# Head transposes and the output projection in the bank of the transposed outputs

**Trace summary.** The page is one execution under the profiler, slowest core; times in us unless marked ns, Lnnn a source line. Parts: engine busy times, 40 slices in busy tenths (PEclk is TensorE's granted clock), DMA queues, the critical chain, the costliest instruction groups (busy, mean ns, idle before and its releaser), DMA issues. The chain is left out here.

```text
span 898.5 us, 23651 instructions
## 1 busy us (share of the span) xinstructions
PE 720.4 (80%) x9473; PEld 384.4 (43%) x9473; DVE 708.2 (79%) x1027; ACT 533.7 (59%) x806; POOL 464.9 (52%) x1195
## 2 busy tenths in 40 slices
PE   3796824999999999965777887764799999999994
PEld 2585611344444444432344444444244444444442
DVE  5679926898999999834799999983888888888861
ACT  2565420777777777844455555551377777777782
POOL 2235662676667666731344444441376656665671
PEclk9999965799999999986889888886589999999996
DMA  6023352122121222000021111112222111111103
GB/s 187 36 100 113 115 185 87 57 57 57 57 57 56 57 57 57 21 2 25 1 87 56 69 70 71 70 71 101 60 57 56 56 57 56 57 57 55 53 10 93
DMA packets 62652, 59.50 MB, mean 66 GB/s; under 512 B 10160, under 2 KB 57808, under 8 KB 62544
## 3 DMA queue, kind: packets, MB, share of 16 engines
q1 hardware_dynamic: 61680, 56.95, 20.0%
q10 hardware_dynamic: 864, 1.05, 0.5%
HBM read 29.92 MB, written 27.26 MB: 64 GB/s over the span
## 5 line engine op out<-in xcount | busy, mean ns | idle before, releaser
L937 DVE TENSOR_REDUCE a_nmax<-a_ring 128x2 f32<-128x1024 f32 (+3 forms) x448 | 393.3, 910 | 50.9 <-PE a_ring L820 45.4
L1016 ACT ACTIVATE a_probs<-a_ring 128x1024 f32<-128x1024 f32 x320 | 325.9, 1022 | 104.2 <-PE a_ring L837 101.3
L1111 POOL TENSOR_SCALAR_AFFINE_SELECT a_probs<-a_probs 128x256 f32<-128x256 f32 (+1 forms) x448 | 190.8, 440 | 128.2 <-ACT a_probs L1016 127.4
L853 PE MATMUL a_ps_o<-a_probs,a_vh 128*25 128x256 f32 (+2 forms) x2560 | 189.4, 388 | 0.0
L808 PE MATMUL a_ring<-kh,qm 48*64 48x512 bf16 (+3 forms) x2048 | 136.3, 322 | 42.6 <-DMA qm<-q_img 20.7
L837 PE MATMUL a_ring<-qm,kh 51*64 51x512 bf16 (+3 forms) x2048 | 135.0, 319 | 7.8 <-DMA qm<-a_nrows 6.3
L837 PEld LDWEIGHTS a_ring<-qm,kh 51*64 51x64 bf16 x2048 | 42.8, 105 | 110.0 <-issue 66.6
L808 PEld LDWEIGHTS a_ring<-kh,qm 48*64 48x64 bf16 x2048 | 53.1, 110 | 82.7 <-ACT a_probs L1016 30.7
L820 PE MATMUL a_ring<-amask,identb 64*64 64x128 bf16 (+2 forms) x1280 | 86.8, 240 | 0.0
L853 PEld LDWEIGHTS a_ps_o<-a_probs,a_vh 128*25 128x25 f32 x2560 | 53.9, 102 | 59.0 <-POOL a_probs L1111 17.6
L1412 ACT ACTIVATE f_act_g<-f_ps_g 128x352 f32<-128x352 f32 x32 | 14.9, 465 | 53.8 <-PE f_ps_u L1291 53.8
(11 more groups left out here) (226 smaller groups left out, 1232.4 us busy)
## 6 DMA issues: line engine op xcount, KB each, us to landing
kh<-k_img SPq DMA_DIRECT2D x128, 96.0 KB, 2.2
qm<-q_img SPq DMA_DIRECT2D x128, 96.0 KB, 2.2
k_img<-c_kp SPq DMA_DIRECT2D x8, 384.0 KB, 2.3
q_img<-c_qp SPq DMA_DIRECT2D x8, 384.0 KB, 3.0
q_img<-f_qp SPq DMA_DIRECT2D x8, 384.0 KB, 2.5
k_img<-f_kp SPq DMA_DIRECT2D x8, 384.0 KB, 2.3
x<-in_x SPq DMA_DIRECT2D x8, 256.0 KB, 7.8
k_img<-c_kp SPq DMA_DIRECT2D x8, 256.0 KB, 2.6
```

Of the source, the lines that this page charges most:

```text
L853: last = nc.tensor.matmul(ps_o[32 * k:32 * k + OW + VW, c0:c1], vh[:, j, 8 * (m // 2 % 2) + 2 * k + m % 2, :], probs[:, m % 2, v, r, c0 + ...
L937: nc.vector.tensor_reduce(out, ins, AX.X, ALU.max, negate=True).then_inc(s["a_reduced"], 1)
L1016: nc.scalar.activation(probs[:, m % 2, v, :, :].rearrange("p r t -> p (r t)"), ring[:, SLOT["b", g], :, :].rearrange("p r t -> p (r t)"), ...
L1111: nc.gpsimd.affine_select(diagonal, diagonal, [[0, diagonal.shape[1]], [1, P]], ALU.is_ge, 0.0, base=0, channel_multiplier=-1).then_inc(s[ ...
```

**Timings so far.**

| | before |
|---|---|
| time, median of 3 runs | 899.92 us |
| the profiled execution: time / span | 900.55 / 898.5 us |
| TensorE busy | 720.4 us, 80% |
| VectorE busy | 708.2 us, 79% |
| ScalarE busy | 533.7 us, 59% |
| GpSimd busy | 464.9 us, 52% |
| mean granted TensorE clock | 0.894 |

**Task.**

```python
# layer 0 (layer 1 alike: rotary q and k, GELU on them, no gates)
scores = einsum('bhqd,bhkd->bhqk', Q, K) / sqrt(8)
scores = where(causal, -1e9, scores) * head_gates[:, :, None, None]
attn   = softmax(scores, axis=-1)
out    = einsum('bhqk,bhkd->bhqd', attn, V)
out    = out.transpose(0, 2, 1, 3).reshape(b, l, d)
x      = x + (out @ wo.T + bo) + ffn          # one 128x128 projection for each sequence
```

**Modification.** The transposed heads and the projection go into ps_w, and leave the order of the ring, which is then plain b, a, b, a. The projection is issued at t = 3 and not at t = 4. For the reuse of ps_w there are new waits: the transposes of the heads wait for the copy of the row maxima that lay there, and the next transposes of maxima and of outputs wait until VectorE has added the projection to x (`x_added`). The wait for the zeroed output bank is kept for the first quad alone.

```diff
@@ ring_order
-            if q % 4 == 2 and q >= 6 and t == 1:
-                order.append(("h", q // 4 - 1))
-            if q % 4 == 2 and q >= 6 and t == 4:
-                order.append(("w", q // 4 - 1))
@@ transpose_max
                     if m >= 5:
                         pe.wait_ge(s["w_read"], base["w_read"] + (m - 3) // 2)
+                    if m >= 8 and m % 4 == 0:
+                        pe.wait_ge(s["x_added"], base["x_added"] + m // 4 - 1)
@@ transpose_octet
+                    if m >= 2 and m % 2 == 0:
+                        pe.wait_ge(s["x_added"], base["x_added"] + m // 2)
@@ transpose_heads
-                    slot_free(("h", n))
+                    pe.wait_ge(s["nrows_ready"], base["nrows_ready"] + min(4 * n + 8, QUADS))
                     pe.wait_ge(s["outputs_ready"], base["outputs_ready"] + 2 * (n + 1))
                     for t in range(TT):
-                        last = nc.tensor.transpose(ring[:, SLOT["h", n], 0, t * P:t * P + P], heads[:, t, :], ident[:, :])
+                        last = nc.tensor.transpose(ps_w[:, t * P:t * P + P], heads[:, t, :], ident[:, :])
@@ project_out
-                    slot_free(("w", n))
                     pe.wait_ge(s["headst_ready"], base["headst_ready"] + n + 1)
                     for t in range(TT):
-                        last = nc.tensor.matmul(ring[:, SLOT["w", n], 0, t * P:t * P + P], headst[:, t * P:t * P + P], wo, start=True, stop=True)
+                        last = nc.tensor.matmul(ps_w[:, t * P:t * P + P], headst[:, t * P:t * P + P], wo, start=True, stop=True)
@@ TensorE's loop
-                        if q % 4 == 2 and q >= 6 and t == 4:
+                        if q % 4 == 2 and q >= 6 and t == 3:
                             project_out(q // 4 - 1)
@@ add_x (VectorE), copy_heads (ScalarE): the source
-ring[:, SLOT["w", n], 0, :]
+ps_w[:, :]
-ring[:, SLOT["h", n], 0, :]
+ps_w[:, :]
```

More of the change, by code:

```diff
@@ L786, in slot_free @@
                         pe.wait_ge(s["a_reduced"], base["a_reduced"] + 7 * (i // 5) + REDUCED[i % 5])
-                    elif kind == "b":
+                    else:
                         pe.wait_ge(s["b_exped"], base["b_exped"] + i + 1)
[L789 to L792, removed]
                 def fill_a(a):
@@ L844, in pv @@
                     if j == 0 and c0 == 0:
-                        pe.wait_ge(s["o_zeroed"], base["o_zeroed"] + 1)
+                        if m == 0:
+                            pe.wait_ge(s["o_zeroed"], base["o_zeroed"] + 1)
                         pe.wait_ge(s["v_ready"], base["v_ready"] + m + 1)
@@ L986, in add_x @@
                     xs = x[:, n * TT:n * TT + TT, :]
-                    nc.vector.tensor_tensor(xs, xs, ring[:, SLOT["w", n], 0, :].rearrange("p (t d) -> p t d", t=TT), ALU.add).then_inc(s["x_added"], 1)
+                    nc.vector.tensor_tensor(xs, xs, ps_w[:, :].rearrange("p (t d) -> p t d", t=TT), ALU.add).then_inc(s["x_added"], 1)
                 for a in range(A_LEAD):
@@ L1039, in copy_heads @@
                     act.wait_ge(s["heads_read"], base["heads_read"] + n + 1)
-                    nc.scalar.activation(headst[:, :], ring[:, SLOT["h", n], 0, :], ACT.Identity).then_inc(s["headst_ready"], 1)
+                    nc.scalar.activation(headst[:, :], ps_w[:, :], ACT.Identity).then_inc(s["headst_ready"], 1)
                 max_rows(0)
```

**Forecast.** TensorE was taken to set the pace in both attentions, VectorE close behind. A loss of 4 to 5 us against a gain of 1 to 3 us, about +2 on 899.92, gave 902.0 us, range 896.5 to 908.5 us.

**After the run.** About level: a run takes 0.39% more time than it did.

The changed kernel takes 905.11 us (median of 20 runs, 902.76 to 906.53), the kernel before 901.72 us in the same comparison (898.50 to 904.37): a ratio of 1.0039, 95% interval 1.0028 to 1.0051, or 3.4 us slower.

What follows compares the result with a forecast made beforehand.

Steps and rivals of the forecast that it cites:

- The freed ring slots: In both attentions, taking two extra units out of the ring spares TensorE stalls: at most 0.2 us per sequence, 1 to 3 us over 16.
- The transpose of maxima was to wait: Behind each projection, TensorE's next transpose of maxima stalls about 0.77 us for VectorE's addition to x, six times per layer.
- the transposes of outputs not at all: Transposes of outputs come later in the attention and should find the addition to x done, so no wait there.
- Part of it was to fall into the wait for ScalarE: Part of the new 0.77 us stall overlaps TensorE's wait for exponentials; net cost 0.35 to 0.45 us, 4 to 5 us in all.
- already hold TensorE there: At the next transpose of maxima, exponentials already make TensorE wait: 6.5 us in 23 waits, 0.28 us each, absorbing part.
- The sum: Whole kernel: 4 to 5 us lost against 1 to 3 us won, about +2 us on 899.92 us.

**Why the prediction was right.**

The prediction was 902.0 us with a range of 896.5 to 908.5 and a slight lean to slower; the kernel went from 901.72 to 905.11 us, a ratio of 1.0039 (1.0028 to 1.0051). The main cause: the projection, moved from t = 4 to t = 3 and so ahead of the last fills of its quad, no longer runs over ScalarE's copy of the head outputs, and the addition to x now ends too late for the next transpose of maxima, which shares its bank. Each sequence, from one projection to the next, grew from 30.00 to 30.24 us in the first attention and from 30.33 to 30.61 us in the second. With the projection put back at t = 4, and all else as changed, the kernel took 898.27 us against 900.81 of the kernel before, and the sequences took 29.96 and 30.33 us.

- **The freed ring slots were to return 1 to 3 us.** Too much. With the transposed heads alone moved out of the ring the kernel took 899.78 us against 900.81, a ratio of 0.9996 (0.9982 to 1.0011); a sequence was 0.04 us shorter in the first attention and no shorter in the second, some 0.2 us over six sequences. The query fill behind the head transposes does start earlier, 0.83 us after they begin and not 1.15, but the exponential after it starts at 1.19 us and not 1.18, and the next query fill, whose slot that exponential must have read, at 2.35 us and not 2.40.
- **The transpose of maxima was to wait about 0.77 us for the addition, six times in each attention, and the transposes of outputs not at all.** Right: 0.68 us, 12 times, 8.2 us in all, and the transposes of outputs have no such wait.
- **Part of it was to fall into the wait for ScalarE, net 0.35 to 0.45 us a sequence.** The right direction, too large, and by an account that lacks half. Net were 0.24 and 0.28 us, or 0.28 us in both attentions against the kernel with the projection put back. With the addition taken ahead of the reductions of t = 4 the whole 0.68 us wait was gone, yet only 0.12 us a sequence came back (30.12 and 30.49 us), and the kernel took 904.65 us.
- **The step that failed** is that one: ScalarE's exponentials, which "already hold TensorE there", were read as a fixed wait of 0.28 us that could only swallow part of the new one. That wait was as short as it was because the projection ran over ScalarE's copy of 0.60 us. With the projection gone from there it grew to 0.51 us as soon as the wait for the addition no longer hid it: the copy makes the exponential start 0.17 us later behind the fill that it reads. When the addition was put first and, besides, the copy cut to 16 of its 512 columns, 5.3 us went (899.37 us) and the sequences were back at 29.96 and 30.33 us. So of the 0.28 us in a sequence, taking the addition out of the way returned 0.12 us, and then the short copy 0.16 us. The two waits overlap, and these shares hold for that order: in the changed kernel itself no wait for the exponential is left at this place, so a shorter copy alone should return little. That was not run.
- **The sum** of +2 us met +3.4 us. The 12 longer sequences make 6 x 0.24 + 6 x 0.28 = 3.1 us of it. That the sum came so near is in part luck: the gain was put at 1 to 3 us where 0.2 us came, and the loss at 4 to 5 us where 12 x 0.28 = 3.4 us came, so the two errors worked against each other. In single traces, parts that nothing edited differ too: between the attentions 241.8 us before and 243.3 after, ahead of the first attention 153.0 and 152.0. How much of this is in the medians stays open.

**What to carry to other kernels.**

Before moving work on the pacing engine to an earlier place, list what ran under it on the other engines: here 1.16 us of projection covered a copy of 0.60 us, and without it the copy cost 0.16 us a sequence, about as much as the 0.12 us that removing the wait for the addition returned. A wait that disappears is worth only its distance to the next one behind it (0.68 us removed, 0.12 us gained), so price a wait by the time between two instructions of the pacing engine with and without it. And split a change of two parts: the shared bank without the move cost nothing, and the move by one step, in the shared bank, brought the whole loss.

**What was not expected of the hardware.**

The part between the attentions, the same instructions in all kernels, took 241.5 to 241.8 us in four traces at a mean granted TensorE clock of 0.80 and 243.3 us in two at 0.79. One place where they part is in the feed-forward, here before and after the change:

```profile
479.90 1.02 PE L1269 MATMUL f_ps_lv<-f_xt,f_wkv 128*32 128x512 f32 x2 [1.42 <-DVE v_all L1506]
480.85 1.98 PE L1275 MATMUL f_ps_r<-f_xt,w 128*128 128x512 f32 x4
```

```profile
481.28 1.89 PE L1265 MATMUL f_ps_lv<-f_xt,f_wkv 128*32 128x512 f32 x2 [1.42 <-DVE v_all L1502]
483.09 3.78 PE L1271 MATMUL f_ps_r<-f_xt,w 128*128 128x512 f32 x4
```

Over the four matmuls into f_ps_r the granted clock was 1.00 (2.4 GHz) in the four short traces, which all took 1.98 us, and 0.50 (1.2 GHz) in the two long ones, which both took 3.78 us, although TensorE had been idle for the same 1.42 us ahead of the pair. A later wait for GpSimd absorbs most of it: the next four matmuls into f_ps_r start 8.29 us behind the pair after the change and 7.73 us before it, so 0.56 us of the 1.5 us arise here, and the rest is not located. Both long traces have the projection at t = 3 and the full copy, so what runs ahead of it may matter; but each kernel was traced once, and no run was made to tell that from chance.
